# Matrix memory with two heads in each block of turned keys; wide expert layers with three banks for the up products and two for the results

**Profile.** How to read it: one execution, slowest core, us unless ns; L and a number is a source line. 1 busy time by engine, 2 the same in 40 slices (tenths; PEclk the granted TensorE clock), 3 DMA queues, 4 the chain that set the end, 5 groups by cost and what they waited for, 6 DMA issues and landing times. The chain is left out here.

```text
span 2195.7 us, 29224 instructions
## 1 busy us (share of the span) xinstructions
PE 1848.8 (84%) x8076; PEld 1236.8 (56%) x8076; DVE 1612.8 (73%) x3598; ACT 1250.5 (57%) x2280; POOL 1192.5 (54%) x1040
## 2 busy tenths in 40 slices
PE   7799999977899999677787888668888699968888
PEld 4677777755677777233342433336665365656666
DVE  5757677753666766489899899978888455656887
ACT  5457666642666766576565765426665433415665
POOL 1336556541455656377887878835555123433555
PEclk9779999969999999899999999889998699978999
DMA  6023333300332333111111121202221000002223
GB/s 162 1 77 108 110 97 107 115 12 10 103 109 101 105 109 99 39 59 68 58 68 58 58 68 68 67 30 83 84 85 40 1 1 0 1 1 70 81 82 116
DMA packets 82950, 148.82 MB, mean 68 GB/s; under 512 B 14983, under 2 KB 22404, under 8 KB 82820
## 3 DMA queue, kind: packets, MB, share of 16 engines
q1 hardware_dynamic: 82820, 147.32, 21.0%
HBM read 143.60 MB, written 3.67 MB: 67 GB/s over the span
## 5 line engine op out<-in xcount | busy, mean ns | idle before, releaser
L892 POOL TENSOR_TENSOR mlp_hl<-mlp_h,mlp_hh 128x512 fp32r<-128x512 f32 x416 | 536.2, 1291 | 431.6 <-ACT mlp_hh L838 415.8
L838 ACT ACTIVATE mlp_hh<-mlp_h 128x512 fp32r<-128x512 f32 x416 | 261.5, 629 | 237.6 <-PE bank L910 114.8
L908 PE MATMUL bank<-mlp_xh,f_hi 128*128 128x512 f32 x800 | 334.6, 418 | 40.8 <-DVE mlp_h L772 18.8
L1762 POOL TENSOR_TENSOR ssm_dbu<-ssm_du,ssm_bs 128x512 f32<-128x512 f32 x256 | 317.7, 1271 | 62.5 <-DVE ssm_st L1665 31.9
L760 DVE SCALAR_TENSOR_TENSOR bank<-bank,bu_sb,mlp_sil 128x512 f32<-128x512 f32 x256 | 193.6, 756 | 171.0 <-ACT mlp_sil L850 164.5
L910 PE MATMUL bank<-mlp_xh,f_lo 128*128 128x512 f32 x800 | 319.1, 399 | 0.0
L909 PE MATMUL bank<-mlp_xl,f_hi 128*128 128x512 f32 x800 | 318.4, 398 | 0.0
L772 DVE TENSOR_TENSOR mlp_h<-bank,mlp_wb 128x512 f32<-128x512 f32 x384 | 265.5, 691 | 24.3 <-DVE bank L760 7.1
L1964 PE MATMUL bank<-ssm_sc,ident 128*128 128x512 f32 x512 | 271.1, 656 | 1.0 <-DVE ssm_sc L1677 1.0
L1864 ACT ACTIVATE bank<-ssm_delta,ssm_negA 128x512 f32<-128x512 f32 x256 | 171.2, 688 | 137.7 <-DVE ssm_st L1665 136.5
L908 PEld LDWEIGHTS bank<-mlp_xh,f_hi 128*128 128x128 f32 x800 | 153.2, 192 | 93.4 <-DVE mlp_h L772 29.1
(11 more groups left out here) (427 smaller groups left out, 3409.5 us busy)
## 6 DMA issues: line engine op xcount, KB each, us to landing
mlp_wb<-mlp_rows SPq DMA_DIRECT2D x512, 128.0 KB, 2.9
ssm_bs<-ssm_rows SPq DMA_DIRECT2D x64, 512.0 KB, 3.5
mlp_wb<-mlp_rows SPq DMA_DIRECT2D x128, 256.0 KB, 3.1
X<-in_L_attn_a_x SPq DMA_DIRECT2D x4, 512.0 KB, 5.8
out<-X SPq DMA_DIRECT2D x8, 256.0 KB, 3.7
st<-in_L_ffn_w SPq DMA_DIRECT2D x3, 512.0 KB, 4.8
mlp_rows<-mlp_wT SPq DMA_DIRECT2D x16, 64.0 KB
ssm_cw<-in_L_attn_a_conv_w SPq DMA_DIRECT2D x1, 512.0 KB, 3.5
```

Of the source, the lines that this page charges most:

```text
L838: nc.scalar.activation(D["hh"][:, b, :], D["h"][:, b, :], ACT.Copy).then_inc(m_hh, 1)
L892: nc.gpsimd.tensor_tensor(D["hl"][:, b, :], D["h"][:, b, :], D["hh"][:, b, :].bitcast(FP32), ALU.subtract).then_inc(m_hl, 1)
L908: nc.tensor.matmul(dst, weights(k, q, 0), hi, start=start, stop=False)
L1762: G.tensor_tensor(D["dbu"][:, u % DBU_RING, :], D["du"][:, c % 2, blk, :], D["bs"][:, g % 2, n % GROUP, :], ALU.mult).then_inc(s_dbu, 1)
```

**Starting point.**

- median of three runs: 2203.8 us
- the profiled execution's own time: 2197.4 us
- span of its profile: 2195.7 us
- TensorE (PE) busy, whole span: 1848.8 us (84%)
- VectorE (DVE) busy, whole span: 1612.8 us (73%)
- 1780 to 1920 us (matrix memory's loop): TensorE / VectorE / ScalarE / GpSimd busy: 133.87 / 85.51 / 54.16 / 55.55 us
- the same stretch, granted TensorE clock: 0.98
- 80 to 470 us (mostly the first wide expert layer): TensorE / VectorE busy: 356.20 / 260.71 us
- the same stretch, granted TensorE clock: 0.93

**Computes.**

```python
# wide expert layer: 32 experts (width 64), the best 8 weighted, and a shared one
gate = silu(einsum('th,ehi->eti', x, Wg) + bg)
up = einsum('th,ehi->eti', x, Wu) + bu
down = einsum('eti,eih->eth', gate * up, Wd) + bd
y = shared + einsum('te,eth->th', w_full, down)

# matrix memory: 8 heads, 8 channels a head for q and k, 16 for v
log_D = lfc[..., :, None] - lfc[..., None, :] + i_pre[..., None, :]   # causal
m = max(log_D, axis=-1); Dmat = exp(log_D - m)
C = einsum('bhsd,bhtd->bhst', q, k) / sqrt(8) * Dmat
n = maximum(abs(sum(C, axis=-1)), exp(-m))
h = einsum('bhst,bhtd->bhsd', C / (n + EPS), v)      # then norm, gate, Wdown
```

**Modification.** In the matrix memory a block of 32 partitions of the turned keys now holds two heads, `r` (first 8) and `r + 4` (next 8), so one tile of keys serves instead of two, and a chunk takes three fills (queries of the first four heads, keys, queries of the last four heads). The two tiles of queries have zeros where the other head of the block lies. The scores of a block come from one matmul with 256 columns instead of two with 128; `kw` has the same layout, so the state product is one matmul with 136 columns instead of two with 68, its state update on VectorE is one instruction instead of two, and the weighting of the keys on GpSimd is two instead of one. The decay at the layer's start takes four matmuls instead of eight. In the wide expert layer the up products go through three banks, and the groups' results alternate between two banks; the wait of a group's first result for ScalarE's copy of the group before falls back by one group.

```diff
         def result_bank(m, par):
-            return banks[5] if m.kind == 1 and par else YB
+            return banks[5] if par else YB
...
             def up_bank(self, par, q):
-                return banks[2 + (q % 4 if self.kind == 0 else (par * self.slots + q) % 3)]
+                return banks[2 + (q if self.kind == 0 else par * self.slots + q) % 3]
 
             def ups(self, q):
 
-                return 3 if self.kind == 1 else 4 if q >= 4 else 5
+                return 3 if self.kind == 1 or q >= 3 else 5 if q else 2
...
             def back(par, j, q, mm):
                 b = m.buffer(par, q)
-                if q == 0 and m.kind == 0:
-                    e.wait_ge(m_yT, j + m.sup0)
-                elif q == 0 and not first(j):
+                if q == 0 and not first(j):
                     e.wait_ge(m_yT, j + (m.sup0 - 1))
...
-                    if b < NB - 1:
-                        if not is_last:
-                            pre(c + 1, 1 - par, (0, 2, 3)[b])
-                    elif far:
-                        pre(c + 2, par, 1)
+                    if b < PRES and not is_last:
+                        pre(c + 1, 1 - par, b)
...
-                for g in range(2):
-                    last = V.scalar_tensor_tensor(D["S"][:, b, g, :], D["S"][:, b, g, :],
-                                                  D["decay"][:, bass.ds(c * (2 * NB) + (g * NB + b), 1)],
-                                                  D["um"][:, k, g * 4 * MV1:(g + 1) * 4 * MV1], ALU.mult, ALU.add)
-                last.then_inc(g_state, 1)
+                V.scalar_tensor_tensor(D["S"][:, b, :, :], D["S"][:, b, :, :], D["decay"][:, bass.ds(c * NB + b, 1)],
+                                       D["um"][:, k, :].rearrange("p (g x) -> p g x", g=2), ALU.mult, ALU.add).then_inc(g_state, 1)
...
-                nc.gpsimd.tensor_tensor(D["kw"][:, k, :, 0:MQK], D["k"][:, k, :].rearrange("p (h d) -> p h d", d=MQK),
-                                        D["WT"][:, bass.ds(c * (NB * MH) + b * MH, MH), None].to_broadcast([P, MH, MQK]),
-                                        ALU.mult).then_inc(g_kw, 1)
+                for g in range(2):
+                    last = nc.gpsimd.tensor_tensor(
+                        D["kw"][:, k, :].rearrange("p (r x) -> p r x", x=32)[:, :, g * MQK:(g + 1) * MQK],
+                        D["k"][:, k, g * 4 * MQK:(g + 1) * 4 * MQK].rearrange("p (r d) -> p r d", d=MQK),
+                        D["WT"][:, bass.ds(c * (NB * MH) + (b * MH + g * 4), 4), None].to_broadcast([P, 4, MQK]), ALU.mult)
+                last.then_inc(g_kw, 1)
...
-            for g in range(2):
-                for b in range(NB):
-                    at = (g * NB + b) * CHUNKS
-                    last = nc.tensor.matmul(banks[6][:, at:at + CHUNKS], D["heads"][32 * b:32 * (b + 1), g, :],
+            for b in range(NB):
+                at = b * CHUNKS
+                last = nc.tensor.matmul(banks[6][:, at:at + CHUNKS], D["heads"][32 * b:32 * (b + 1), :],
...
-                    for g, r in ((g, r) for g in range(2) for r in pair):
+                    for r in pair:
                         at = slice(32 * r, 32 * (r + 1))
-                        last = nc.tensor.matmul(SB[r][:, g * P:(g + 1) * P], D["kT"][at, par, g, cols],
-                                                D["qT"][at, par, g, cols], start=True, stop=True)
+                        last = nc.tensor.matmul(SB[r][:, 0:2 * P].rearrange("p (g t) -> p g t", g=2), D["kT"][at, par, cols],
+                                                D["qT"][at, par, :, cols], start=True, stop=True)
                 last.then_inc(g_s, 1)
...
-                for g in range(2):
-                    last = nc.tensor.matmul(SB[1][:, 2 * P + g * 4 * MV1:2 * P + (g + 1) * 4 * MV1],
-                                            D["kw"][:, k, g * 4:(g + 1) * 4, :].rearrange("p h d -> p (h d)"),
-                                            D["v1"][:, k, g * 4:(g + 1) * 4, 0:MV1], start=True, stop=True)
-                last.then_inc(g_oT, 1)
+                nc.tensor.matmul(SB[1][:, 2 * P:2 * P + n].rearrange("p (h d) -> p h d", h=MH), D["kw"][:, k, :],
+                                 D["v1"][:, k, :, 0:MV1], start=True, stop=True).then_inc(g_oT, 1)
```

More of the change, by code:

```diff
@@ L186, in build @@
             ("lnm", [P, 2, SUP, 2], FP32), ("lnv", [P, 2, SUP], FP32), ("lnr", [P, 2, SUP], FP32),
-            ("brows", [2, P], FP32), ("bcols", [P, 2], FP32), ("if_pad", [P, 2, 32], FP32), ("qk_pad", [P, 2, 2, P], FP32),
-            ("ones", [P, P], BF16), ("indf", [P, MH], FP32), ("ind", [P, MH], BF16), ("head", [P, MH], FP32), ("heads", [P, 2, P], FP32), ("blocks", [P, 4], FP32),
+            ("brows", [2, P], FP32), ("bcols", [P, 2], FP32), ("if_pad", [P, 2, 32], FP32), ("qk_pad", [P, 3, P], FP32),
+            ("ones", [P, P], BF16), ("indf", [P, MH], FP32), ("ind", [P, MH], BF16), ("head", [P, MH], FP32), ("heads", [P, P], FP32), ("blocks", [P, 4], FP32),
             ("causal", [P, P], BF16), ("later", [P, 2], FP32), ("restart", [P, NT], FP32),
@@ L194, in build @@
             ("WT", [P, CHUNKS * NB * MH], FP32), ("RT", [P, CHUNKS * NB * MH], FP32), ("eT", [P, CHUNKS * NB * MH], FP32),
-            ("decay", [P, CHUNKS * 2 * NB], FP32), ("S", [P, NB, 2, 4 * MV1], FP32),
+            ("decay", [P, CHUNKS * NB], FP32), ("S", [P, NB, 2, 4 * MV1], FP32),
             ("xc", [P, 2, W], FP32), ("ac", [P, 2, P], BF16), ("bm", [P, 2, MH, P], BF16),
-            ("qT", [P, 2, 2, W], FP32), ("kT", [P, 2, 2, W], FP32), ("v1", [P, 2, MH, 32], FP32), ("oT", [P, 2, 2 * P], FP32),
-            ("k", [P, 2, MH * MQK], FP32), ("kw", [P, 2, MH, 32], FP32), ("D", [P, 2, MH * P], FP32),
+            ("qT", [P, 2, 2, W], FP32), ("kT", [P, 2, W], FP32), ("v1", [P, 2, MH, 32], FP32), ("oT", [P, 2, 2 * P], FP32),
+            ("k", [P, 2, MH * MQK], FP32), ("kw", [P, 2, P], FP32), ("D", [P, 2, MH * P], FP32),
             ("t1", [P, 2, MH * MV1], FP32), ("um", [P, 2, MH * MV1], FP32), ("T", [P, 2, NB, MH, MV1], FP32),
@@ L1979, in build @@
         POSTS = 8
+        PRES = 3
         SCALE = float(MQK) ** -0.5
@@ L2001, in ml_order @@
             if not begun:
-                for k in range(4):
+                for k in range(PRES):
                     pre(0, 0, k)
@@ L2005, in ml_order, with body @@
             scores(0, 0, 0)
-            pre(1, 1, 1)
-            def body(c, par, is_first, is_last, far=True):
+            def body(c, par, is_first, is_last):
                 for b in range(NB):
@@ L2030, in ml_order @@
             body(CHUNKS - 3, 1, False, False)
-            body(CHUNKS - 2, 0, False, False, far=False)
-            body(CHUNKS - 1, 1, False, True, far=False)
+            body(CHUNKS - 2, 0, False, False)
+            body(CHUNKS - 1, 1, False, True)
             for k in range(4):
@@ L2043, in constants @@
                 for k in range(2):
-                    nc.vector.tensor_copy(D["qk_pad"][:, k, :, :].rearrange("p g (h d) -> p (g h) d", d=32)[:, :, 0:MQK],
-                                          ml_qk_w[:, k, :].rearrange("p (h d) -> p h d", d=MQK))
+                    of_block = D["qk_pad"][:, :, :].rearrange("p n (r x) -> p n r x", x=32)
+                    for g in range(2):
+                        nc.vector.tensor_copy(of_block[:, 1 if k else 2 * g, :, g * MQK:(g + 1) * MQK],
+                                              ml_qk_w[:, k, g * 4 * MQK:(g + 1) * 4 * MQK].rearrange("p (r d) -> p r d", d=MQK))
                     nc.vector.tensor_copy(D["if_pad"][:, k, 0:3 * MH].rearrange("p (r h) -> p r h", h=MH),
@@ L2061, in masks @@
                 nc.vector.tensor_copy(D["ind"][:, :].rearrange("p (h g) -> p g h", g=2), D["indf"][:, :].rearrange("p (g h) -> p g h", g=2))
-                nc.vector.tensor_copy(D["heads"][:, :, :].rearrange("p g (h d) -> p (g h) d", d=32),
-                                      D["head"][:, :, None].to_broadcast([P, MH, 32])).then_inc(g_const, 1)
+                of_block = D["heads"][:, :].rearrange("p (r x) -> p r x", x=32)
+                nc.vector.tensor_copy(of_block[:, :, 0:MQK], D["head"][:, 0:4, None].to_broadcast([P, 4, MQK]))
+                nc.vector.tensor_copy(of_block[:, :, MQK:32], D["head"][:, 4:8, None].to_broadcast([P, 4, 32 - MQK])).then_inc(g_const, 1)
             def stats(i):
@@ L2143, in ml_vector @@
                                          1e-6 if dst == "eT" else 0.0, None, ALU.add)
-            e.wait_ge(g_turn, 6 + 2 * NB)
+            e.wait_ge(g_turn, 6 + NB)
             V.tensor_copy(D["decay"][:, :].rearrange("p (c x) -> p x c", c=CHUNKS),
-                          banks[6][:, 0:2 * NB * CHUNKS].rearrange("p (x c) -> p x c", c=CHUNKS)).then_inc(g_const, 1)
+                          banks[6][:, 0:NB * CHUNKS].rearrange("p (x c) -> p x c", c=CHUNKS)).then_inc(g_const, 1)
             e.wait_ge(g_const, 4)
@@ L2243, in pre_fill @@
             if isinstance(c, int) and c < 2:
[L2244 to L2247, removed]
```

(37 more changed lines are left out.)

**Predicted.** TensorE was taken as the bound in the matrix memory and the wide expert layers. Terms of -21 us and -4 us summed to -25 us; with gains partly eaten by waits the forecast was 2183 us, range 2172 to 2198.

**After the run.** Faster: a run takes 0.51% less time than it did.

The changed kernel takes 2188.89 us, the median of 20 runs (2177.93 to 2202.61), beside 2199.83 us of the kernel before in as many runs (2186.11 to 2215.46). The ratio is 0.9949 with a 95% interval from 0.9931 to 0.9967: 11 us, half of what was forecast. The span of the profiled execution is 2189.3 us, TensorE is busy for 1848.3 us of it (1848.8 before) and its mean granted clock is 0.917 (0.927 before).

The account below looks back on a forecast made before the run.

Parts of the forecast that it names:

- the halved matmuls: Matrix memory loop: halved weight loads of scores and state matmul save 0.44 us in each of 32 units, 14 us.
- The bound: TensorE sets the pace in the matrix memory's loop (busy 133.87 of 140 us) and in the wide expert layers.
- The savings of VectorE and ScalarE: Matrix memory: what these two engines save lies off the path; no gain was counted for it.
- The fill left out in each chunk: Matrix memory loop: one fill in four of turned queries or keys drops, about 7 x 0.96 = 7 us less.
- The decay's 2 us: Matrix memory: four serialized decay matmuls fewer give about 2 us.
- GpSimd's two instructions for the keys: Matrix memory: weighting the keys becomes two instructions, late once a chunk behind the 5.4 us power, costing 2 us.
- The second result bank: Wide expert layers: removes 8.1 us of waits for ScalarE's copy; half may come back as the next wait, so -4 us.
- The third up bank: Wide expert layers: hardly costs; in the closest case the multiply ends at 210.12 and the up product starts at 210.49.
- the other side that was feared: Wide expert layers: VectorE late uses up 0.37 us of slack; 1.5 us in 16 groups eats 24 us, about 2206 us.

**Why the prediction was right in direction and range, and twice too large.**

The main cause of the outcome: the forecast summed up 25 us, cut to 21 for waits to come, of which TensorE really lost some 16 us of work and waits (an estimated 8.4 us in the matrix memory's loop at full clock, 2.0 in its opening, 5.7 in the expert layers; 17.7 us by the runs compared at one clock). The largest miss is the halved matmuls, which gave 3 to 6 us instead of 14. A granted clock that was lower on average (0.9186 in 20 runs of the changed kernel, 0.9222 in 25 of the kernel before) took 5 to 7 us back: 3.6 times the 1.86 us that 0.001 of clock costs in the changed kernel's runs is 6.7, and 11 us remained. That the clock costs this much was shown by filling with matmuls, whose results nobody reads, one standstill of TensorE of 0.98 us in each chunk: 17.1 us at 1.2 GHz vanished from the loop, which became 6.3 us shorter, and the kernel took 2183.1 us instead of 2193.3.

- The range held with help from the start: the forecast was counted from 2203.8 us, the median of three runs, and 20 runs gave 2199.83.
- The bound was read rightly. In the matrix memory's loop and in the wide expert layers TensorE is busy nearly all of the time, before and after. The savings of VectorE and ScalarE, put down as off the path, brought little: in a chunk's second unit, where TensorE waits for VectorE, 0.13 us that stay with the halvings undone (6.59 us, 6.72 before the change).
- The step that failed first: halved weight loads were to save 0.44 us a unit, 0.24 in the state product and 0.2 in the scores, 14 us in all. The state product gave 0.16 (0.59 to 0.43 us) and the scores 0.01 (1.20 to 1.19), and where TensorE then waits for VectorE even that is lost. Undoing both halvings alone put a unit at full clock that has no wait from 5.69 back to 5.86 us, but a chunk of four only from 23.92 to 24.31: some 3 us in all (5.7 by the runs at one clock). The scores stream the same columns as before, and a weight load there starts while the matmul of another block of rows runs, so the loads that went had cost nothing. In the state product the matmuls of 68 columns had started 0.11 us apart, as their loads did; with 136 columns there are half as many of both. That this is why the one gained and the other did not is read from the traces and not tested by itself. The Trainium skill says on the page "TensorE: Matmul & The Clock Gate", in "The mechanism" of its part on packing, that a weight load overlaps running matmuls only when it goes to another group of rows. The trace does not bear out the "only": in the wide expert layers a load of the whole array (0.19 us) starts together with a matmul that also uses the whole array, and the next matmul starts 0.23 us later. Where the two differ, the measurement decides.

```profile
204.26 0.40 PE L910 MATMUL bank<-mlp_xh,f_lo 128*128 128x512 f32 x1
204.27 0.19 PEld L908 LDWEIGHTS bank<-mlp_xh,f_hi 128*128 128x128 f32 x1
204.50 0.39 PE L908 MATMUL bank<-mlp_xh,f_hi 128*128 128x512 f32 x1
```

- The fill left out in each chunk was sized well: 0.96 us forecast, 0.92 us less in the chunk's fourth unit (6.74 to 5.82). Seven were forecast in all; six went from the loop and two from the layer's opening.
- The decay's 2 us came out by luck. The opening lost 2.0 us, but not by the four decay matmuls fewer: the decay took TensorE 1.71 instead of 3.73 us, and TensorE then waited 7.45 instead of 4.85 us for GpSimd's `ml_bm`. The 2.0 us are a fill that had stood between the first scores and the loop. GpSimd's two instructions for the keys made TensorE wait 0.6 us in three times in all, not 2 us.
- The second result bank did what was forecast, and somewhat more: 8.1 us of waits for the copied results are gone, and 2.4 us of them came back as waits for GpSimd's split (7.6 to 10.0 us), where half was expected to. The two layers' spans are 5.7 us shorter by the profiles. The reason for the waits is one: in the second layer's last group GpSimd makes the small instructions of the next layer's normalisation (843.27 to 846.82 us after the change, and once more from 856.10). ScalarE waits 2.4 us for them, which had made its copy of the results late, and GpSimd's own split stands behind them, which is what TensorE now waits for. The third up bank cost nothing; the 0.37 us between VectorE's end and the up product stayed 0.37 us. So the other side that was feared, 1.5 us in each of 16 groups, did not come.
- The step that was missing altogether: the sum took every microsecond at the clock of the profile before. With the expert layers changed alone and the matrix memory untouched, the layers were shorter (the second 334.7 instead of 336.6 us), but the kernel took 0.9997 of before (0.9964 to 1.003) at a mean clock of 0.9188, and in its profile, one of its slower runs, the untouched loop of the matrix memory took 206 us at a granted clock of 0.91 instead of 196 us at 0.97. With the matrix memory changed alone the mean clock was 0.9246 and the kernel took 0.9918 of before (0.9891 to 0.9946).

Not settled is why the mean clock is lower whenever the expert layers are changed (0.9150 to 0.9188 in the three such kernels without filled standstills). The largest difference between the two profiles lies between the two wide expert layers: the stretch with the RNN there took 112.25 us at a granted clock of 0.68 instead of 101.88 at 0.80, which is 10.4 us more where both layers together had gained 5.7. In all five profiles with the changed expert layers the clock had already fallen when the first layer's last transposes ran (1.11 us for the four instead of 0.66); in both profiles without it had not. But that is not the whole of it: with the matrix memory changed alone, and the layers as before, the same stretch took 109.17 us at 0.72. The waits of TensorE ahead of these transposes are the same, 0.77 and 0.90 us for GpSimd. No run tells whether the shorter layer moves these standstills to a worse moment or something else does. Nor was it tried to fill them.

**What to carry to other kernels.**

Before counting a halved number of matmuls as a gain, see from start to start what the group takes and ask what its weight loads hide behind: eight fewer of them a unit brought 0.01 us where the same columns still streamed through four blocks of rows, two fewer brought 0.16 us in matmuls of 68 columns, and only in units without another wait. A matmul less is worth nothing where the next one waits for another engine: four fewer in the opening only lengthened a wait for GpSimd. A removed wait should be followed to the engine that was late, since it stands again at the next thing which that engine feeds. In a stage bound by TensorE look at the standstills of about a microsecond and at the granted clock behind them: here one of them, filled with work that nobody reads, was worth 10.2 us by the medians (some 6 by the ratios), where the whole change brought 11.

**What the runs showed of the hardware.**

A standstill of TensorE of 0.9 to 1.0 us, between matmuls that keep it busy, can be followed by a stretch at 1.2 GHz, and mostly is not: the same wait comes in seven of the eight chunks. In mid-loop one of them led to a fall in the kernel before (6.8 us), one in both profiles of the changed kernel (17.1 us both times), one with the matrix memory changed alone (27.3 us), two with the expert layers changed alone (3.4 and 13.7 us) and four with the halvings undone (3.4 to 13.7 us). With the wait filled there was none in the one profile taken.

The Trainium skill says on the page "TensorE: Matmul & The Clock Gate", in "Loop structure matters more than you think", that VectorE's copy out of PSUM does not break TensorE's warmth, in a loop whose next matmuls follow at once. Here TensorE stood 0.98 us for such a copy, and the clock fell to 1.2 GHz behind it, so the sentence is no help where the matmuls have to wait for the copy.

The mean granted clock of one kernel spreads from 0.912 to 0.925 over 20 runs, and with it the time from 2202.61 to 2177.93 us, more than twice what the change brings. A single profile therefore says little about a change of half a per cent: the one of the kernel before had 0.927, above the average of its runs (0.922).
